# A graph layer on one core: the last half's sixth tile comes by single rows instead of by an indirect gather

## The diff under test

Pair 11 gets row copies too: 128 rows of tile 805, the sixth and last of the last half. SyncE's 80 are put in slots of 16, 20, 8, 24, 0, 12 and 0; ScalarE's 48 come in 11 turns, five rows in each of the first four and four in each of the others. After pair 11 SyncE delivers the tile into `gathered`, GpSimd gathers 5 tiles instead of 6, and the message of block 201 also waits for the delivery.

```diff
+LAST_SLOTS = [(0, 16), (16, 36), (36, 44), (44, 68), (68, 68), (68, 80), (80, 80)]
+LAST_TURNS = {4 + i: (80 + 4 * i + min(i, 4), 84 + 4 * i + min(i + 1, 4)) for i in range(PAIR * UNIT - 5)}
+ROW_LAST = TILES - 1 - UNITS * UNIT * BLOCK
...
-                each_last = max(0, min(BLOCK, TILES - (UNITS * UNIT + s) * BLOCK))
+                each_last = max(0, min(BLOCK, TILES - 1 - (UNITS * UNIT + s) * BLOCK))
...
-            if known(v):
+            if known(v) and v == 0:
                 eng.wait_ge(h_out, 32 * len(CHUNKS))
             else:
                 eng.wait_ge(row_copied, 16 * v)
...
-                rows = not (known(v) and v == ROW_GROUPS)
-                slots = ROW_SLOTS if rows else [None] * len(ROW_SLOTS)
-                if rows:
-                    sp.dma_start(row_idx[:, :], row_src[:, bass.ds(TILE * v, TILE)]).then_inc(row_idx_in, 16)
-                load_half(u + 1, 0, (v, 0), (None, slots[0]), first=v if rows else None)
+                slots = LAST_SLOTS if known(v) and v == ROW_GROUPS else ROW_SLOTS
+                sp.dma_start(row_idx[:, :], row_src[:, bass.ds(TILE * v, TILE)]).then_inc(row_idx_in, 16)
+                load_half(u + 1, 0, (v, 0), (None, slots[0]), first=v)
...
             pair(ROW_GROUPS)
+            deliver(ROW_GROUPS + 1, 0, ROW_LAST)
...
-            gather(UNITS, 0, TILES - UNITS * UNIT * BLOCK)
+            gather(UNITS, 0, ROW_LAST)
...
-                    rows = not (known(v) and v == ROW_GROUPS)
-                    if rows and i == min(ROW_TURNS):
+                    if i == min(ROW_TURNS):
                         rows_free(act, v)
-                    turn(u + i // UNIT, i % UNIT, part=ROW_TURNS.get(i) if rows else None)
+                    turn(u + i // UNIT, i % UNIT,
+                         part=(LAST_TURNS if known(v) and v == ROW_GROUPS else ROW_TURNS).get(i))
...
+                if known(u) and u == UNITS and s == ROW_LAST // BLOCK:
+                    dve.wait_ge(row_copied, 16 * (ROW_GROUPS + 1))
...
-        "row_src": src_rows[ROW_TILES].reshape(1, -1),
+        "row_src": src_rows[ROW_TILES + [TILES - 1]].reshape(1, -1),
```

More of the change, by code:

```diff
@@ L54 @@
 ROW_J = HTILES - PMAX - 1
+LAST_SLOTS = [(0, 16), (16, 36), (36, 44), (44, 68), (68, 68), (68, 80), (80, 80)]
+LAST_TURNS = {4 + i: (80 + 4 * i + min(i, 4), 84 + 4 * i + min(i + 1, 4)) for i in range(PAIR * UNIT - 5)}
 ROW_TILES = [(2 * u + 1) * HTILES + ROW_J for u in range(3, UNITS, PAIR)]
 ROW_GROUPS = len(ROW_TILES)
-assert UNITS % PAIR == 1 and ROW_GROUPS == UNITS // PAIR - 1 and max(b for _, b in ROW_TURNS.values()) == TILE and HTILES - PMAX - ROW_J == 1
+ROW_LAST = TILES - 1 - UNITS * UNIT * BLOCK
+assert UNITS % PAIR == 1 and ROW_GROUPS == UNITS // PAIR - 1 and max(b for _, b in ROW_TURNS.values()) == max(b for _, b in LAST_TURNS.values()) == TILE and HTILES - PMAX - ROW_J == 1
 def peg_before(u, k):
@@ L346, in load_half @@
                     rows_free(sp, first)
-                if parts[1] is not None:
+                if parts[1] is not None and parts[1][0] < parts[1][1]:
                     row_gathers(sp, parts[1], row_numbers(mybir.EngineType.SP, parts[1]))
```

## The computation

```python
h = jnp.maximum(_layernorm(x, axis=-1), 0.0)            # x: 3125 x 96
# edges: 103125, sorted by dst
t = jax.nn.relu(edge_attr @ W1.T + b1)
w = t @ W2.T + b2
msg = w * h[src]
agg = jax.ops.segment_sum(msg, dst, num_segments=x.shape[0])
out = x + jax.nn.relu(h @ Ws.T + bs + agg @ Wn.T + bn)
```

## The kernel as it stood

| what | value |
|---|---|
| time, median of 3 | 834.39 us |
| profiled execution: time, span | 833.97 us, 832.1 us |
| PE busy | 786.0 us (94%) |
| DVE busy | 650.2 us (78%) |
| POOL busy | 623.8 us (75%) |
| ACT busy | 234.2 us (28%) |
| POOL indirect gathers | 632 of 957 ns, idle before them 192.7 us, of it 188.2 "issue" |
| chain that ended last | PE 36%, POOL 24%, issue 15%, DMA 10%, SPq 10% |

### One profiled run, no edit

The page is one execution under the profiler, slowest core; times in us unless marked ns, Lnnn a source line. Parts: engine busy times, 40 slices in busy tenths (PEclk is TensorE's granted clock), DMA queues, the critical chain, the costliest instruction groups (busy, mean ns, idle before and its releaser), DMA issues.

```text
span 832.1 us, 27581 instructions
## 1 busy us (share of the span) xinstructions
PE 786.0 (94%) x7240; PEld 713.9 (86%) x7240; DVE 650.2 (78%) x2310; ACT 234.2 (28%) x376; POOL 623.8 (75%) x657
## 2 busy tenths in 40 slices
PE   1699999999999999999999999999999899999996
PEld 1599999998998899899998888898898799999996
DVE  8978877877878678688787777787777687787884
ACT  8722222222222223123222222222222122222221
POOL 7777777777777777777777777777777777777774
PEclk9699999999999999999999999999999999999997
DMA  7764344435435433534534544444353354345451
GB/s 202 147 115 103 85 101 101 94 85 119 92 85 103 106 84 85 123 84 89 123 84 86 112 95 89 103 104 89 83 123 87 85 106 103 84 102 108 93 115 32
DMA packets 161243, 83.41 MB, mean 100 GB/s; under 512 B 136750, under 2 KB 149920, under 8 KB 161166
## 3 DMA queue, kind: packets, MB, share of 16 engines
q1 hardware_dynamic: 136228, 49.46, 28.4%
q0 software_dynamic: 20736, 31.89, 17.8%
q10 hardware_dynamic: 4202, 1.36, 0.7%
HBM read 52.97 MB, written 2.40 MB: 67 GB/s over the span
## 4 chain that ended last, share of the span: by engine, by line
PE 36%; POOL 24%; issue 15%; DMA 10%; SPq 10%; DVE 2%; ACT 1%; POOLq 0%; DVEq 0%
POOL gathered L449 24%; PE ps_g L712 21%; PE ps_l L683 8%; SPq L285 6%; DMA gathered<-h_rows,idx 5%; PE ps_ag L695 5%; DMA stackT<-stack 4%; PE ps_l L667 2%; SPq L278 2%; SPq L366 1%; DVE msg L902 1%; DMA x_sb<-x_in 1%; ACT h_sb L512 1%; DVE pick L877 0%; DMA idx<-src_half 0%
## 5 line engine op out<-in xcount | busy, mean ns | idle before, releaser
L449 POOL DMA_INDIRECT gathered<-h_rows,idx x632 | 604.6, 957 | 192.7 <-issue 188.2
L712 PE MATMUL ps_g<-h_part,pick 125*128 125x288 bf16 x3675 | 678.3, 287 | 0.0
L712 PEld LDWEIGHTS ps_g<-h_part,pick 125*128 125x128 bf16 x3675 | 361.1, 116 | 15.0
L877 DVE TENSOR_SCALAR pick<-srcx 125x384 bf16<-125x384 f16 x1250 | 344.2, 343 | 4.1 <-issue 3.2
L683 PE MATMUL ps_l<-w_sb,relu 97*128 97x96 f32 x1616 | 292.3, 264 | 0.0
L683 PEld LDWEIGHTS ps_l<-w_sb,relu 97*128 97x128 f32 x1616 | 266.3, 193 | 21.5
L695 PEld LDWEIGHTS ps_ag<-hot,msg 128*96 128x96 f32 x1616 | 232.5, 166 | 25.3 <-DVE msg L902 3.2
L695 PE MATMUL ps_ag<-hot,msg 128*96 128x32 f32 x1616 | 226.5, 223 | 2.9 <-DVE msg L902 2.5
L527 ACT ACTIVATE relu<-ps_l 96x512 f32<-96x512 f32 x202 | 119.3, 592 | 368.6 <-PE ps_l L667 208.6
L902 DVE TENSOR_TENSOR msg<-ps_l,gathered 128x384 f32<-128x384 f32 x202 | 112.2, 555 | 99.4 <-PE ps_l L683 90.9
L495 ACT CAST stack<-nat_r 128x816 bf16<-128x816 f32 x52 | 45.6, 877 | 210.9 <-DVE nat_r L797 203.2
(11 more groups left out here) (83 smaller groups left out, 119.2 us busy)
## 6 DMA issues: line engine op xcount, KB each, us to landing
row_sb<-h_rows SPq DMA_DIRECT2D x880, 0.4 KB
gathered<-h_rows,idx POOLq DMA_INDIRECT x632
srcb<-src_rows SPq DMA_DIRECT2D x51, 187.5 KB
row_sb<-h_rows ACTq DMA_DIRECT2D x528, 0.4 KB
nat<-attr_half SPq DMA_DIRECT2D x53, 136.0 KB
out_rows<-fin_sb ACTq DMA_DIRECT2D x24, 46.9 KB
x_sb<-x_in SPq DMA_DIRECT2D x1, 1050.0 KB
idx<-src_half SPq DMA_DIRECT2D x52, 8.0 KB
```

The costliest lines, as they stand in the source:

```text
L449: pool.indirect_dma_start(g_sb[k][:, j, :], None, rows[:, :], bass.IndirectOffsetOnAxis(ap=idx_sb[k][:, j:j + 1], axis=0)).then_inc(gather ...
L712: last = mm(ps[:, 0:NPARTS * D], pick[k][:, c, at, 0:TILE], h_part[:, c].rearrange("p n f -> p (n f)"), start=(c == 0), stop=(c == NC - 1))
L877: last = v.tensor_scalar(pick[k][:, c, PMAX - PEG[k]:PMAX, 0:TILE], srcx[k][:, cols].rearrange("p (j e) -> p j e", e=TILE), float(c), None ...
```

## Forecast, written ahead of the run

GpSimd's gathers were taken to set the time at the end of the program. One gather fewer gave 834.39 - 1.25 = 833.14 us, so 833.1 us was predicted, range 832.2 to 834.6 us.

## Timing with the edit

About level: a run takes 0.32% more time than it did.

The change made the kernel slower. The median of 16 runs is 836.81 us (834.74 to 838.54), against 834.06 us for the kernel before (16 runs, 832.36 to 836.96). The ratio is 1.0032, with a 95% interval of 1.0023 to 1.0041: 2.7 us lost, where 1.25 us had been forecast as gained. Single executions of one kernel differ by up to 4.6 us here, so the medians carry the result. The profiled execution of the changed kernel took 835.04 us (span 833.2 us), the second fastest of its 16, and that of the kernel before 833.97 us (span 832.1 us): the two traces lie only 1.1 us apart, where the medians lie 2.7 us apart.

A forecast was written before the change was run, and what follows sets the result against it.

The forecast's parts named there:

- One gather fewer saves 1.25 us: End of the program: GpSimd's last gather goes away, the one before lands at 823.56 instead of 824.81 us, saving 1.25 us.
- ScalarE's 48 copies cost nothing: Last group: 48 of the 128 added row copies go on ScalarE; the sum gave them no cost.
- SyncE's copies put one transpose off to 795 or 796 us, its data are wanted near 798 us, and TensorE stalls about a microsecond: Last group: 20 and 8 rows, 11.3 us, delay the transpose issued at 788.41 us; TensorE may stall about a microsecond.
- TensorE's room of 1.4 us takes the stall up: Before the last message: layer two is ready 1.4 us earlier than the message, which absorbs TensorE's stall.
- Everything behind the last message moves with it as a whole: End of the program: all behind the last message is one serial tail and should move up whole, 1.25 us.
- such a gain: TensorE's last scatter, 1.46 us before: a somewhat higher clock could give 0.3 us more, not counted on.
- The delivery is there about 3 us after 817.0 us, well before 823.6 us: Finished tile: delivered after the index load at 817.00 us, there about 3 us later, well before 823.6 us.
- GpSimd does not wait for TensorE's stall: Last group: GpSimd goes on without waiting for TensorE's stall of about a microsecond.
- The tail: Slower side: transpose lands over 3 us too late, TensorE finishes last instead of GpSimd, 836.2 us; slower by over 0.2%: 0.10.

## Afterwards

### Why the prediction was wrong

The main cause: SyncE can't take 80 more row copies in the last group and still issue its other DMAs in time. A copy takes 0.41 us of SyncE's program (9.77 us for 24), and 80 take 33 us. The group is some 55 us long and also holds three transposes and all loads. Between 770 and 824.4 us SyncE had waited 34.7 us in the kernel before, and 0.2 us were left in the changed one: the copies used up all the slack, and each DMA behind them went out later. In the changed kernel the transposes, the index load for the last half and the delivery came late. TensorE waited 2.24 us and 1.87 us for transposed attributes, lost 1.7 us to a lower clock after the first wait (an estimate from the mean granted clock of 0.66 over 5 us), and the last message now waited for its layer two, not for a gather. With SyncE's 80 copies alone the ratio to the kernel before was 1.0043 (1.0031 to 1.0056), with ScalarE's 48 alone 0.9979 (0.9970 to 0.9988), and with none 0.9984 (0.9975 to 0.9993).

Point by point:

- **One gather fewer saves 1.25 us: right.** Without any row copies in the last group the kernel took 833.49 us, ratio 0.9984, so 1.3 us less.
- **ScalarE's 48 copies cost nothing: right.** With them alone the kernel took 833.17 us. In the changed kernel five copies kept ScalarE's queue for 2.04 us between two relus that are 3 to 4 us apart.
- **SyncE's copies put one transpose off to 795 or 796 us, its data are wanted near 798 us, and TensorE stalls about a microsecond: this step failed.** Three things were wrong in it. An issue at 795 or 796 us and a stall of a microsecond behind 798 us leave 3 to 4 us for the transposed data to land. The queue's row, 1.95 us, is the time of issuing. In the changed kernel the transpose was issued at 797.21 us and landed 6.56 us later in the chain of waits, and TensorE started on it at 803.89 us. The trace of the kernel before could have told it, for its chain of waits has a transpose that took 6.38 us to land. I also looked at one slot only, where each slot makes the next one late: the first transpose was already put off from 772.89 to 778.65 us by the 16 rows ahead of it, which gave the first wait of 2.24 us. And I counted a stall by its own length, but TensorE ran at the lower clock level after the first one, with 0.66 of full speed as the mean of 785 to 790 us.
- **TensorE's room of 1.4 us takes the stall up: this failed with it, by size.** Block 188 began 0.56 us earlier in the changed kernel than in the one before, block 192 1.84 us later (785.02 against 783.18 us), and block 196 5.59 us later (803.89 against 798.30 us). So TensorE fell 6.2 us behind between blocks 188 and 196, which is about the sum of 2.24, 1.87 and 1.7 us. In the kernel before its last layer two had been ready 2.7 us before the last message; now it was ready 5.6 us later, and the message started 2.9 us late (827.81 against 824.89 us).
- **Everything behind the last message moves with it as a whole: not so in these two executions.** From the start of the last message to the end of the span it took 7.2 us in the kernel before and 5.4 us in the changed one. The last scatter took 0.84 instead of 1.46 us, with a mean granted clock of 0.99 instead of 0.50 from 825 to 830 us; the forecast had named such a gain, put it at 0.3 us and left it out. From the issue of the last store to the end of the span it was 2.1 instead of 3.5 us, and no run explains that. So the two traces end 1.1 us apart although the messages lie 2.9 us apart, and that 2.9 us is close to the 2.7 us of the medians is no proof of the sum.
- **The delivery is there about 3 us after 817.0 us, well before 823.6 us: wrong, and hidden by TensorE's lateness.** It went out at 824.36 us, 7 us after the 817.3 us that I had assumed, and later than the 823.6 us at which the message was to start. With the 1.90 us from issue to landing that the same delivery took in the run with the rows behind the transposes, it landed at about 826.3 us by my estimate. So with every transpose in time, this delivery would still have made the last message later than the 824.89 us of the kernel before. When the same 80 rows stood behind the transposes, the delivery went out at 827.08 us, the last message waited 4.89 us for it, and the ratio was 1.0028 (1.0019 to 1.0037), as slow as the change within the intervals.
- **GpSimd does not wait for TensorE's stall: no run speaks against it, but it waited 0.95 us for something else.** The forecast did not ask what else SyncE would bring late. The index load for the last half left SyncE at 812.88 us instead of 800.63 us, and the first gather of the last half waited 1.25 us for it instead of 0.30 us.
- **The tail was named rightly, but priced too low in chance.** The way to the slower side was that TensorE becomes the last because one transpose lands over 3 us too late. That is what happened, with 836.81 us where that sentence had 836.2 us, and I gave it a tenth. That the number is so near is in part luck: there were two late transposes, a lower clock and a late delivery in place of the one late transpose.

That the loss is SyncE's time, and not an even price of each row in the DMA engines, rests on two runs. ScalarE's 48 copies of the same size cost nothing that shows, and the run with 60 of SyncE's rows in slots made to fit took 834.12 us, ratio 0.9989 (0.9979 to 0.9999), although it moves three quarters of SyncE's rows. A cost by the row would have left 1.001 to 1.003. What was not tried is 60 rows in the slots of the change, which would part number from placing, and another placing of all 80; two placings, with the rows ahead of the transposes and behind them, both lost. How the loss divides among the slots also stays open: with only the 16 rows of the first slot the ratio was 0.9993 (0.9980 to 1.0005), which doesn't tell a small cost from none.

On reading a queue's row: the Trainium skill, page "Perfetto Trace Analysis", section "DMA Instruction — HWDGE (DVE, Sync)", says that the profiled window of such a DMA ends when the sequencer is free, and that the moving of the data lies outside it. This case's trace agrees: 2.85 us in SyncE's queue, 6.56 us from issue to landing. In the kernel before, the chain of waits shows such a landing too (start us, us, what):

```profile
651.99 6.38 DMA stackT<-stack
```

### What to carry to other kernels

An engine that is said to be idle because it only issues DMAs has a schedule with deadlines all the same: before giving it work, lay out its program over the stretch, with every issue, register load and wait, and carry each delay on to the next item. Price a transfer by its landing, which the chain of waits gives, not by its row in the queue. Waits that add up to more than the new work (34.7 us against 33 us here) are not yet room for it, because they lie ahead of deadlines. Where the work didn't fit here, another order only changed which deadline was missed first, so ask how much fits and leave the rest elsewhere.

### What the runs showed of the hardware

The clock did not follow the length of a wait. TensorE waited 2.24 us near 783 us in the changed kernel and 1.65 us near 784 us in the run with SyncE's rows alone, and the mean granted clock of the 5 us after was 0.66 and 0.68; waits of 1.87 and 2.54 us near 803 us in the same two runs were followed by 1.00. So a stall of this size cost its length in one case and nearly twice that in the other, and I have no explanation from these traces for which it is.

A transpose issued by SyncE took 1.6 to 3.0 us in its queue in these traces, from 640 us on. Where one stands in the chain of waits, it took 4.3 to 6.9 us from issue to landing.
